# Expert rows from counts on TensorE, scattered by batch, in place of rows found by searching on VectorE

## The edit

The sixteen searches, the key table and the row-number step go. In their place, for each batch, the gate marks the chosen experts as 0 or 1 in bf16 (`chosen`). TensorE adds up in one PSUM bank, for each token and expert, the expert's first row (`expert_row`), how many earlier tokens of the same tile chose it (a triangular matrix), how many in the earlier tiles of the batch, and how many in earlier batches (`seen`). VectorE turns this into eight row numbers for each token (`rank`), with rows beyond an expert's 128 sent to spare rows. GpSimd then scatters each token's row (256 values, 64 weights, the token's number) eight times into `slots`, in expert order: 32 indirect DMAs of 128 rows for each batch. `slots` is first filled with zeros and the spare token number, 8 large DMAs after the first stage.

In the expert stage an expert's rows are then contiguous, and SyncE loads them with a plain DMA; GpSimd keeps only the accumulating adds. An expert's three weight blocks lie side by side in HBM, 768 values for each of 128 partitions, one DMA in place of two; they land in the space of the cross-attention weights, and the first eight are loaded during the last batch. The result of the shared expert has its own buffer and is stored by SyncE. The gate product is 66 columns wide, was 65. The written orders of the loop are rearranged.

```diff
-ROW = D + E
+ROW = D + E + 1
+GW = E + 2
+SLOTS = E * CAP
+DROPPED = 2 * SLOTS
...
-         "vector": ("SRTKp", "SRTQ", "SRTp", "SRTh")}
+         "vector": ("SRTK", "SRTQ", "SRT", "SRTh")}
...
+        cross_w = sb("cross_w", [P, 3, DC, H * HD2])
+        wv2, wk2, wq2 = (cross_w[:, i, :, :] for i in range(3))
...
-        wup = zT[:, :, :].rearrange("p u n -> p (u n)").rearrange("p (s c n) -> p s c n", s=EU, c=DC)
-        wdn = pT[:, 1, 0, :, :].rearrange("p a (b n) -> p (a b) n", b=2)
+        we = cross_w[:, :, :, :].rearrange("p a c n -> p (a c n)").rearrange("p (s c n) -> p s c n", s=EU, c=DC + 1)
...
+            def load_weights(n, s):
+                sp.dma_start(we[:, s, :, :], e_w[bass.ds(n, 1)].rearrange("o p (c n) -> p (o c) n", c=DC + 1)).then_inc(we_in[s], 16)
+
+            def load_tokens(n, s):
+                sp.dma_start(xg[:, s, :], slots[bass.ds(n * CAP, CAP), :]).then_inc(xg_in[s], 16)
+
+            earlier_stage_issued(sp, LAST)
+            for s in range(2):
+                load_weights(s, s)
+            g_written(sp, LAST, "K2", UNITS - 1)
+            g_written(sp, LAST, "Q2", UNITS - 1)
+            for s in range(2, EU):
+                load_weights(s, s)
...
+            store_y0(LAST, slice((B - 1) * SEQ, B * SEQ))
+            for j in range(TOPK):
+                sp.wait_ge(scattered[j], 16 * NT * B)
+            for s in range(EU):
+                load_tokens(s, s)
             with sp.Fori(1, TURNS) as r:
-                weights(r)
+                for s in range(EU):
+                    n = r * EU + s
+                    sp.wait_ge(e_down, n + 1 - EU)
+                    load_weights(n, s)
+                    sp.wait_ge(e_yo, n + 1 - EU)
+                    load_tokens(n, s)
...
@@ GpSimd @@
+                elif kind == "rank":
+                    pool.wait_ge(rows_done, at.batch + 1)
+                    pool.wait_ge(zero_out, 16 * (6 + E // 8))
+                    alone(pool)
+                    for t in range(NT):
+                        for j in range(TOPK):
+                            pool.indirect_dma_start(out=slots, out_offset=bass.IndirectOffsetOnAxis(ap=rows[:, t * TOPK + j:t * TOPK + j + 1], axis=0),
+                                                    in_=x2s[:, t, :], in_offset=None).then_inc(scattered[j], 16)
...
+            for i in range(E // 8):
+                pool.dma_start(slots[i * 8 * CAP:(i + 1) * 8 * CAP, :].rearrange("(a p) n -> p a n", p=P),
+                               zero[:, 0:ROW].rearrange("p (o n) -> p o n", o=1).to_broadcast([P, 8, ROW])).then_inc(zero_out, 16)
...
-                    if not last_turn:
-                        gather(s)
...
@@ TensorE @@
+                elif kind == "rank":
+                    pe.wait_ge(chosen_done, at.batch + 1)
+                    pe.wait_ge(seen_done, 1 + at.batch)
+                    dst = bank(at, "rank", 0)
+                    nc.tensor.matmul(dst[:, 0:NT * E], earlier[:], chosen[:].rearrange("p t e -> p (t e)"), start=True, stop=False,
+                                     skip_group_check=True)
+                    nc.tensor.matmul(dst[:, 0:NT * E], identb[:], expert_row[:], start=False, stop=False, skip_group_check=True)
+                    for t in range(NT):
+                        for before in [seen[:]] + [chosen[:, u, :] for u in range(t)]:
+                            i = nc.tensor.matmul(dst[:, t * E:(t + 1) * E], onesb[:], before, start=False, stop=False, skip_group_check=True)
...
@@ VectorE @@
-            def search(b, r):
...
-                nc.vector.max(found[:, 8 * r:8 * r + 8], keys[:]).then_inc(pick, 1)
...
-                nc.vector.match_replace(keys[:], found[:, 8 * r:8 * r + 8], keys[:], 0.0).then_inc(pick, 1)
...
+            def rank(at):
+                g_written(v, at, "rank", 0)
+                ranks = g_bank(at, "rank", 0)[:, 0:NT * E].rearrange("p (t e) -> p t e", t=NT)
...
+                link(nc.vector.scalar_tensor_tensor(out=gexp, in0=ranks, scalar=0.0,
+                                                    in1=expert_end[:].rearrange("p (o e) -> p o e", o=1).to_broadcast([P, NT, E]),
+                                                    op0=ALU.add, op1=ALU.is_ge))
+                link(nc.vector.scalar_tensor_tensor(out=place, in0=gexp, scalar=float(DROPPED), in1=ranks, op0=ALU.mult, op1=ALU.add))
+                v.sem_inc(g_sem(at, "rank", 0), 1)
+                link(nc.vector.tensor_tensor(place, place, chosen[:], ALU.mult))
                 for t in range(NT):
+                    i = nc.vector.max(top8[:, t, :], place[:, t, :])
                 link(i)
+                link(nc.vector.tensor_tensor(top8[:], top8[:], spare_row[:].rearrange("p (t k) -> p t k", t=NT), ALU.min))
+                nc.vector.tensor_copy(rows[:], top8[:].rearrange("p t k -> p (t k)")).then_inc(rows_done, 1)
+                link(nc.vector.tensor_reduce(seen_now[:], chosen[:].rearrange("p t e -> p e t"), AX_X, ALU.add))
+                nc.vector.tensor_tensor(seen[:], seen[:], seen_now[:], ALU.add).then_inc(seen_done, 1)
...
-            for r in range(EARLY, CAP // 8):
-                search(B, r)
...
@@ the host's layout of the weights @@
+    beside = _np.ascontiguousarray(_np.concatenate([up[:, 0:P, :], up[:, P:2 * P, :], down], axis=2))
```

More of the change, by code:

```diff
@@ L34 @@
 EU = 8
-EARLY = 4
 AHEAD = 12
@@ L107, in cross_attention_timeline @@
         order += tail.get(n, [])
-    return [event for event in order if event[0] != "pick" or event[1] < CAP // 8]
+    return order
 TURNED_BY_VECTOR = (0,)
@@ L131 @@
[L131 to L135, removed]
@@ new lines @@
+    S2:21 R2:20 S2:22 Q2:6 R2:21 T2:20 S2:23 R2:22 R2:23 K2:7 S2:24 R2:24 S2:25 Q2:7 S2:26 T2:24 R2:25 S2:27 R2:26
+    S2:28 R2:27 S2:29 S2:30 R2:28 R2:29 T2:28 S2:31 R2:30 R2:31 M:0,0 M:0,1 M:0,2 M:0,3 M:0,4 o2:0 M:0,5 M:0,6 M:0,7
+    o2:1 M:1,0 ln2:0 M:1,1 norm2:0 V2:1 M:1,2 M:1,3 M:1,4 M:1,5 M:1,6 M:1,7 gate:0 M:2,0 M:2,1 ug:0 M:2,2 uu:0 ug:1
+    M:2,3 uu:1 M:2,4 M:2,5 rank:0 M:2,6 ug:2 V2:3 M:2,7 SM:0 M:3,0 uu:2 M:3,1 M:3,2 M:3,3 ug:3 uu:3 M:3,4 M:3,5
+    M:3,6 RS:0 M:3,7 down:0 SM:1 down:1 RS:1 SM:2 RS:2 SM:3 RS:3 o1:0 o1:1 ln1:0 K2:0 norm1:0 K2:1
@@ L254, in build @@
         bo2r = sb("bo2r", [P, D])
-        token_key = sb("token_key", [P, NT])
-        slot_no = sb("slot_no", [P, 1])
-        turned = sb("turned", [P, P])
+        earlier = sb("earlier", [P, P], BF16)
+        onesb = sb("onesb", [P, P], BF16)
+        expert_row = sb("expert_row", [P, NT * E], BF16)
+        expert_end = sb("expert_end", [P, E])
+        spare_row = sb("spare_row", [P, NT * TOPK])
+        token_no = sb("token_no", [P, NT])
         sum_rows = sb("sum_rows", [P, 4])
@@ L301, in build @@
         grest = probs[:, 0, 1, 0:NT * E].rearrange("p (t e) -> p t e", t=NT)
-        keyv = probs[:, 0, 1, NT * E:].rearrange("p (t h e) -> p t h e", t=2, h=2)
+        place = probs[:, 0, 1, NT * E:].rearrange("p (t e) -> p t e", t=NT)
         top8 = sb("top8", [P, NT, TOPK])
+        chosen = sb("chosen", [P, NT, E], BF16)
+        seen = sb("seen", [P, E], BF16)
+        seen_now = sb("seen_now", [P, E])
+        rows = sb("rows", [P, NT * TOPK], U32)
         gtmp = sb("gtmp", [P, NT, 4])
         sig = sb("sig", [P, NT])
-        keys = sb("keys", [P, CAP + SEQ // 2])
-        found = sb("found", [P, CAP])
         hid = zT[:, KV1:KV1 + FU, :]
         tnh = [probs[:, 1, 1, :], probs[:, 2, 0, :]]
[L314 to L318, removed]
         idx_add = sb("idx_add", [P, EU], U32)
         xg = v2s[:, :, :].rearrange("p a n -> p (a n)")[:, 0:EU * ROW].rearrange("p (s n) -> p s n", s=EU)
-        wup = zT[:, :, :].rearrange("p u n -> p (u n)").rearrange("p (s c n) -> p s c n", s=EU, c=DC)
-        wdn = pT[:, 1, 0, :, :].rearrange("p a (b n) -> p (a b) n", b=2)
+        we = cross_w[:, :, :, :].rearrange("p a c n -> p (a c n)").rearrange("p (s c n) -> p s c n", s=EU, c=DC + 1)
         xgT = pT[:, 1, 1, 0:2, :].rearrange("p a (s n) -> p (a s) n", s=2)
@@ L385, in build @@
         gate_step = sem("gate_step")
-        keyv_done = sem("keyv_done")
+        chosen_done = sem("chosen_done")
+        rank_step = sem("rank_step")
+        rows_done = sem("rows_done")
+        seen_done = sem("seen_done")
+        scattered = [sem(f"scattered{j}") for j in range(TOPK)]
         tanh_done = sem("tanh_done")
         gated = sem("gated")
-        table_out = sem("table_out")
-        keys_in = sem("keys_in")
         y0_done = sem("y0_done")
         y0_out = sem("y0_out")
-        batch_out = sem("batch_out")
         zero_out = sem("zero_out")
[L395 to L401, removed]
         xg_in = [sem(f"xg_in{i}") for i in range(EU)]
@@ L510, in load_cross @@
                 sp.wait_ge(id_zero, 2)
-                for dst, src in ((bkc[:], bK), (bqc[:], bQ), (bvc[:], bV), (wk2[:], WK), (wq2[:], WQ)):
+                for dst, src in ((bkc[:], bK), (bqc[:], bQ), (bvc[:], bV), (wk2, WK), (wq2, WQ)):
```

(129 more changed lines are left out.)

140 lines of the change are left out of this document (62 added, 78 removed).

## The computation

```python
logits = x @ gate_w                          # 4096 tokens x 64 experts
probs = softmax(logits)
w, idx = top_k(probs, 8)
w = w / sum(w)
e_flat = idx.reshape(-1); w_flat = w.reshape(-1); tok = arange(A) // 8
onehot = one_hot(e_flat, 64)
pos = (cumsum(onehot, axis=0) - 1)[e_flat]   # how many earlier tokens chose this expert
slot = minimum(pos, 128)                     # beyond 128 a choice is dropped
buf = zeros((64, 129, 256)).at[e_flat, slot].set(x[tok])
gu_e = buf @ expert_gate_up_w                # 256 -> 2 x 128
act = silu(gu_e[..., :128]) * gu_e[..., 128:]
out_e = act @ expert_down_w                  # 128 -> 256
y = where(pos < 128, out_e[e_flat, slot] * w_flat, 0)
return y.reshape(T, 8, H).sum(axis=1) + shared
```

## The kernel as it stood

| what | value |
|---|---|
| median time | 2270.59 us |
| the profiled execution's own time | 2264.24 us |
| its span in the profile | 2262.5 us |
| busy: TensorE matmul / VectorE / ScalarE / GpSimd | 1945.5 / 1331.9 / 985.4 / 272.8 us |
| max, one of 140 recorded (128 x 384 keys) | 0.55 us |
| match_replace with its value load, one | 0.54 + 0.09 us |
| first and last gather of the expert stage | 2019.95 and 2204.58 us |
| last accumulating scatter issued | 2221.84 us |
| gate products of the last batch, 16 records 65 wide | 3.6 us, 419 ns each |

### Profiler output for the unedited kernel

One profiled execution on the slowest core, in us unless ns is written; L12 is line 12 of the kernel. 1 busy time (PEld: TensorE's weight loads), 2 busy tenths in 40 slices (PEclk: granted clock), 3 DMA queues, 4 the chain that ended last, 5 costly groups with the idle time before them and its releaser, 6 DMA issues.

```text
span 2262.5 us, 33619 instructions
## 1 busy us (share of the span) xinstructions
PE 1945.5 (86%) x10259; PEld 1109.1 (49%) x10259; DVE 1331.9 (59%) x3235; ACT 985.4 (44%) x2361; POOL 272.8 (12%) x257
## 2 busy tenths in 40 slices
PE   5999999989999999989899999899999989755550
PEld 2355545554555455554555455545555455434440
DVE  4457664766476646755576647664766467354334
ACT  1546344644465254625463446444562546212223
POOL 2010001000000001000100010000000000028885
PEclk8799999998999899989999999989998989879995
DMA  7202000200012000200020002000120000049987
GB/s 215 82 29 52 15 13 30 52 24 13 20 34 52 12 11 30 55 18 16 28 54 15 13 30 52 24 13 20 33 54 12 11 1 1 12 136 224 214 194 244
DMA packets 78267, 122.02 MB, mean 54 GB/s; under 512 B 12448, under 2 KB 50592, under 8 KB 77440
## 3 DMA queue, kind: packets, MB, share of 16 engines
q1 hardware_dynamic: 62256, 86.78, 13.6%
q0 software_dynamic: 15824, 32.94, 6.6%
HBM read 82.30 MB, written 37.13 MB: 53 GB/s over the span
## 4 chain that ended last, share of the span: by engine, by line
PE 70%; DMA 9%; DVE 7%; ACT 6%; issue 5%; POOL 2%; SPq 0%; DVEq 0%; ACTq 0%; POOLq 0%
PE G L788 33%; DMA sum<-xT,idx_add 7%; PE G L938 7%; PE T L930 7%; PE S L920 6%; PE T L853 5%; PE S L829 4%; PE S L843 4%; ACT pT L493 2%; DVE negmax L1293 2%; PE G L867 1%; PE G L861 1%; PE S L915 1%; ACT probs L1054 1%; ACT zT L1044 1%
## 5 line engine op out<-in xcount | busy, mean ns | idle before, releaser
L1293 DVE TENSOR_REDUCE negmax<-S 128x1 f32<-128x512 f32 x512 | 325.1, 684 | 150.3 <-PE S L829 143.2
L1097 ACT ACTIVATE pT<-S 128x512 f32<-128x512 f32 x512 | 274.1, 600 | 235.9 <-PE S L843 233.4
L1054 ACT ACTIVATE probs<-S,negmax 128x128 f32<-128x128 f32 (+3 forms) x512 | 266.2, 529 | 81.9 <-DVE negmax L1173 80.9
L1173 DVE TENSOR_REDUCE negmax<-S 128x2 f32<-128x256 f32 (+3 forms) x256 | 209.2, 820 | 65.3 <-PE S L920 65.3
L930 PE MATMUL T<-ident,probs 128*128 128x128 f32 x1280 | 192.4, 282 | 56.7 <-ACT pT L493 39.4
L493 ACT COPY pT<-T 128x512 f32<-128x512 f32 (+2 forms) x192 | 153.8, 801 | 166.4 <-PE T L930 165.3
L930 PEld LDWEIGHTS T<-ident,probs 128*128 128x128 f32 x1280 | 142.4, 142 | 138.0 <-issue 76.5
L920 PE MATMUL S<-k2s,parts 64*128 64x128 f32 (+3 forms) x1536 | 188.6, 351 | 0.0
L788 PE MATMUL G<-wo,zT 128*128 128x256 f32 x768 | 175.0, 385 | 10.9 <-DVE zT L1303 6.0
L1182 DVE TENSOR_SCALAR probs<-probs,rrow 128x128 f32<-128x128 f32 (+3 forms) x512 | 174.8, 384 | 9.1
L938 PE MATMUL G<-pT,v2s 128*64 128x512 f32 (+3 forms) x1024 | 161.3, 459 | 4.9 <-ACT pT L493 4.9
(11 more groups left out here) (164 smaller groups left out, 2609.3 us busy)
## 6 DMA issues: line engine op xcount, KB each, us to landing
zT<-fn_expert_gate_up_w_dram SPq DMA_DIRECT2D x64, 256.0 KB, 3.3
q_parts<-q1parts SPq DMA_DIRECT2D x32, 256.0 KB, 2.3
pT<-L_ffn_expert_down_w_dram SPq DMA_DIRECT2D x64, 128.0 KB, 3.7
k1st<-k_parts SPq DMA_DIRECT2D x48, 128.0 KB, 4.1
q1st<-q_parts SPq DMA_DIRECT2D x96, 64.0 KB, 4.5
parts<-q_parts SPq DMA_DIRECT2D x96, 64.0 KB, 2.2
token_table<-x2s POOLq DMA_DIRECT2D x8, 640.0 KB, 3.7
xT<-in_x_turned_dram SPq DMA_DIRECT2D x8, 512.0 KB, 4.1
```

The source lines that it names most:

```text
L1054: nc.scalar.activation(probs[:, n % 3, j, 0:w], s_slot(at, "S2", n)[:, j, 0:w], ACT.Exp, bias=negmax[:, n % 4, j:j + 1], accum_out=rowsum[ ...
L1097: nc.scalar.activation(p1[:, i // 2, 2 * (i % 2) + j, :], s_slot(at, "X", n)[:, j, :], ACT.Exp).then_inc(s_sem(at, "X", n, j), 1)
L1173: nc.vector.tensor_reduce(negmax[:, n % 4, :], s_slot(at, "S2", n)[:, :, 0:w], AX_X, ALU.max, negate=True).then_inc(nm_ready, 1)
L1293: nc.vector.tensor_reduce(negmax1[:, g % 2, j, i % 2, i // 2:i // 2 + 1], s_slot(at, "M", n)[:, j, :], AX_X, ALU.max, negate=True).then_in ...
```

## Expected

The prediction took TensorE to pace the batch loop and GpSimd's alternation of add and gather the expert stage. Gains of 8 + 7 + 18 (34 net of the later start) = 33 us off 2270.6 gave 2237 us, range 2205 to 2265.

## Measured

The edit saved 2.3% of the run time.

The changed kernel took 2213.3 us (median of four runs, 2209.2 to 2220.0) against 2268.6 us for the kernel before, measured beside it: a ratio of 0.9768, 95% interval 0.974 to 0.9795, so 55 us less. The profiled execution has a span of 2209.3 us (before: 2262.5).

A forecast was written before the change was run, and what follows sets the result against it.

The forecast's parts named there:

- The loop: Seven batch passes: searches, 19 us of VectorE a batch, mostly hid behind TensorE; leaving them out gains 8 us.
- TensorE's work: In the batch loop: stays about level, as a dozen small counting products come and two transposes go.
- The last cross-attention: Last batch: nothing hides the searches, one in each 13.2 us unit; six or seven units gain about 7 us.
- The later start of the expert stage: After the last batch: token loads wait for 32 scatters of 41 to 61 us; 8 to 28 us lost, about 16 likely.
- the 2023 us that I took: Start of the expert stage in the kernel before: its first tokens arrive at some 2023 us.
- The expert stage: Without gathers on GpSimd, 3.18 us an expert falls to 2.65 us: 64 x 0.53 = 34 us gained.
- the way to the other side: Expert stage held by DMA, scatters as dear as accumulating ones: 28 us lost, some 20 gained, 2279 us; slower had 0.11.

## Afterwards

### Why the prediction was right on the direction and wrong on where the time came from

The main cause of the 55 us is the loop: its seven passes fell from 1684.5 to 1634.5 us, and this came from the rearranged orders of the loop together with the absence of the searches. With the old orders put back alone the changed kernel took 2262.9 us against 2265.9 us before, no gain at all. With the searches left out of the kernel before, old orders kept, the seven passes still took 1684.5 us. With the searches put back under the new orders they took 1677.4 us in the traced execution. In these traces leaving out the searches alone gives nothing, the new orders alone 7 us, and both 50. How much the orders give alone varies: with the searches back, four executions of the kernel took 2227.2 to 2259.2 us, 7 to 39 us less than before.

- **The loop, forecast 8 us, measured 50.** The step was that the loop would gain a little from VectorE's 19 us of searches a pass, most of them hidden. Hidden they were, even wholly. What failed is that the rearranged orders were given no term. In the old order TensorE waited 5.4 us in a pass's first part (up to the norm behind the cross-attention) for ScalarE's copies of the transposed probabilities, whether VectorE searched or not; in the new one 1.6 us, and 0.9 us more for VectorE (1.9 us, was 1.0). With the searches put back there TensorE waited 4.5 us for VectorE: the new order needs VectorE free. The new order up to the end of the cross-attention is worth 31.5 us over the loop in the traces, the new order behind it 17.6 us (30.4 and 19.2 us by the medians of the whole kernel). TensorE's work did not quite stay level, as forecast: with the old orders and no searches, the change's other work cost 1.7 us a pass in the part behind the cross-attention.
- **The granted clock had no term either.** In 240 us of the loop before, the granted clock was 0.96, and I read over it. Added up as (1 - granted clock) times the time, the kernel before lost 75.1 us of its seven passes and the changed one 39.1 us. Parts of a pass with equal loss, compared before and after, still became 3.3 us a pass shorter, so I estimate that the clock carries about 27 of the 50 us and not all 36. The clock loss went up again, to 78.4 us, with the searches put back, and to 61.4 us with the old orders. What of an order makes the clock hold is open: in one trace of the changed kernel it fell behind the same norm for about 14 us in one pass and for about 3.5 us in the next, with TensorE almost equally busy just behind the norm (66% to 100% of each slice of 2.5 us in both), and no run set the clock by itself.
- **The last cross-attention, forecast 7 us, measured 7.4.** The number came out right in part by luck: leaving out the searches alone brought 3.5 us there (138.0 to 134.5). The clock in that stage rose from 0.93 to 0.97 with the change, and what brought the other 3.9 us was not tested.
- **The later start of the expert stage, forecast 16 us (8 to 28), measured 6.6.** The term was oversized because a plain scatter was put between a gather (0.98 us) and an accumulating scatter (1.59 us). It takes 0.96 us, 32 of them 40 us with the gaps. Two further readings were off and partly cancel. The first gather of the kernel before was issued at 2016.0 us, not at 2020.0 us, which was the fourth, so its first tokens were in use at 2019.1 us, 4 us sooner than the 2023 us that I took. In the changed kernel the new rows were known 25 us after the last norm ahead of the expert stage, where I took 27.5, and landing and loading took 4 us, where I took 6.
- **The expert stage, forecast 34 us, measured 2.8.** This step failed. I took GpSimd's strict alternation of add and gather, 3.18 us, as the limit, and let the pace fall to 2.65 us without gathers, because the same bytes went in fewer, larger pieces. From the first to the last add the mean pace was 3.10 us before and became 3.05 us. The DMA engines, 94% busy before and after, were a second limit right behind: they moved 216 GB/s of the old mix and 220 GB/s of the new. With the weight loads of 384 KB an expert left out the pace fell to 2.32 us, which shows that their traffic sets it. I had named DMA engines that hold the stage at 3.1 us only as the way to the other side, together with a scatter as dear as an accumulating one; the first half came true, the second did not. GpSimd merely changed from working to waiting (134 us busy in 167 us before, 79 in 160 us after).

The total came out nearer than its parts: 33 us forecast, 55 us measured, since 42 us missed in the loop and 31 us too much in the expert stage partly cancel. The forecast range, 2205 to 2265 us, held the measured 2213.3 us for a reason that it did not contain: that is luck.

### What to carry to other kernels

In a hand-ordered pipeline, an order is a cost like any other: here an engine set free brought nothing while the other engines kept the order that was made for it busy, and the order made for it free lost 38 of 53 us by the medians, and 14 us in the fastest run, when the work came back. Read TensorE's granted clock in short slices and add up the loss beside the waits; here it was 75 us in a loop that seemed 94% busy. The sum is an upper bound: compare stretches of equal loss to see what it is worth. Where one engine strictly alternates, look at the DMA share beside it: here it stood at 0.94, taking the gathers off GpSimd bought 2.8 us, and leaving out 384 KB of loads an expert bought another 43 us.

### What the runs showed of the hardware that was not expected

- The clock amplifies small things. In the new orders, 19 us of VectorE work a pass cost 43 us over seven passes in one execution, 39 of them clock loss, and the kernel's time varied from 2227 to 2259 us. The Trainium skill, page "TensorE: Matmul & The Clock Gate", Part 1, says that the point at which the clock changes varies from run to run for one kernel; these runs agree, with 2227.2 us at a granted clock of 0.945 and 2259.2 us at 0.929.
- Larger pieces did not make the DMA engines faster in this mix. In 140 us of the expert stage the queues had these lines (queue: packets, MB, share of 16 engines), before and then after:

```profile
q0 software_dynamic: 8428, 12.96, 53.4%
q1 hardware_dynamic: 18310, 17.31, 39.8%
```

```profile
q1 hardware_dynamic: 12848, 24.93, 66.6%
q0 software_dynamic: 6371, 5.81, 27.0%
```

  The hardware queue, which carried the weights alone before and the weights and token rows after, moved 19.4 KB per us of an engine's time before (17.31 MB over 0.398 x 16 x 140 us) and 16.7 after, when its packets were twice as large. The Trainium skill, page "DMA: Bandwidth & Descriptors", section "Bandwidth", gives higher rates for larger transfers; this does not show here, with 384 KB in one transfer in place of 256 and 128 KB, beside accumulating writes.
- The DMA engines' busy share did not follow the work that they were given. With the weights' bytes gone, 129 GB/s still held the engines 76% busy. In 110 us of that expert stage the lines are:

```profile
q0 software_dynamic: 6842, 6.24, 50.1%
q1 hardware_dynamic: 6749, 7.70, 26.1%
```

  The hardware queue, now token rows alone, moved 16.8 KB per us of an engine's time (7.70 MB over 0.261 x 16 x 110 us), as much as with the weights. The accumulating adds, alone on the software queue, moved 7.1 KB per us of an engine's time (6.24 MB over 0.501 x 16 x 110 us), against 9.6 with the weight loads beside them (5.81 MB over 0.270 x 16 x 140 us): the same adds, closer together, held the engines longer for their bytes.
